# Group 0 of a paged attention: new values and first probabilities ahead of the next keys, casts for group 2 sooner, and one division of group 1 behind its maxima

**Profile.** One profiled execution on the slowest core, in us unless ns is written; L12 is line 12 of the kernel. 1 busy time (PEld: TensorE's weight loads), 2 busy tenths in 40 slices (PEclk: granted clock), 3 DMA queues, 4 the chain that ended last, 5 costly groups with the idle time before them and its releaser, 6 DMA issues.

```text
span 202.8 us, 3574 instructions; the slowest of 8 cores (200.0 to 202.8 us)
## 1 busy us (share of the span) xinstructions
PE 191.7 (95%) x1121; PEld 153.4 (76%) x1121; DVE 144.9 (71%) x386; ACT 117.6 (58%) x351; POOL 108.0 (53%) x129
## 2 busy tenths in 40 slices
PE   7469999999996999999999999999999999999994
PEld 6369544598795697698689869868986986877993
DVE  1720498426987789787998798799879887868441
ACT  2111399606485679557757765775776579474400
POOL 4202563586208683893698189359818935570000
PEclk9879999999999999999999999999999999999999
DMA  5699999569999958144350805535000500500001
GB/s 104 195 288 340 304 346 324 187 212 261 262 289 334 318 221 288 43 191 162 148 204 14 303 11 200 167 145 191 19 0 6 200 0 3 179 29 2 3 0 52
DMA packets 6356, 33.19 MB, mean 164 GB/s; under 512 B 1313, under 2 KB 1825, under 8 KB 3778
## 3 DMA queue, kind: packets, MB, share of 16 engines
q1 hardware_dynamic: 4898, 27.72, 40.9%
q0 software_dynamic: 1440, 5.24, 8.2%
HBM read 32.70 MB, written 0.26 MB: 163 GB/s over the span
## 4 chain that ended last, share of the span: by engine, by line
PE 82%; ACT 6%; DMA 6%; DVE 2%; another core or an unknown queue 1%; POOL 1%; issue 1%; ACTq 0%
PE bank L1411 12%; PE pair L1427 10%; ACT p L865 6%; PE bank L1374 6%; PE pair L1359 5%; PE pair L1355 5%; PE pair L1356 5%; DMA lw<-in_adapters,rows 4%; PE bank L1283 3%; PE bank L1284 3%; PE bank L1287 3%; PE pair L1374 3%; PE bank L1205 2%; PE pair L1455 2%; PE pair L1143 2%; PE bank L1395 2%
## 5 line engine op out<-in xcount | busy, mean ns | idle before, releaser
L365 POOL TENSOR_TENSOR wg_l<-w_raw,wg_h 128x768 fp32r<-128x768 f32 x24 | 43.9, 1863 | 1.8 <-DVE wg_h L575 1.3
L969 ACT ACTIVATE prob<-prob,stats 128x640 f32<-128x640 f32 x32 | 26.6, 832 | 11.6 <-DVE stats L663 11.6
L663 DVE CUSTOM_DVE_ANT_0 prob<-pair,key_mask,stats 128x640 f32<-128x640 f32 x32 | 28.1, 878 | 5.8 <-PE pair L1359 5.8
L392 POOL TENSOR_TENSOR qk<-qk,qk_sin 128x512 f32<-128x512 f32 x7 | 8.9, 1279 | 28.1 <-DVE qk_sin L591 28.0
L1427 PE MATMUL pair<-wo_w,OT 128*128 128x512 f32 x48 | 21.6, 592 | 0.0
L1355 PE MATMUL pair<-KT_h,QT_h 128*128 128x320 f32 x64 | 20.4, 319 | 0.0
L1359 PE MATMUL pair<-KT_h,QT_l 128*128 128x320 f32 x64 | 19.9, 310 | 0.1
L1356 PE MATMUL pair<-KT_l,QT_h 128*128 128x320 f32 x64 | 19.8, 309 | 0.0
L977 ACT ACTIVATE PT_h<-bank 128x512 fp32r<-128x512 f32 x26 | 15.4, 598 | 5.9 <-PE bank L1374 5.9
L402 POOL TENSOR_TENSOR V_l<-v_raw,V_h 128x512 fp32r<-128x512 f32 x8 | 11.7, 1467 | 12.0 <-ACT V_h L957 12.0
L675 DVE TENSOR_SCALAR prob<-prob,stats 128x640 f32<-128x640 f32 (+2 forms) x33 | 17.9, 565 | 0.3
(11 more groups left out here) (227 smaller groups left out, 509.7 us busy)
## 6 DMA issues: line engine op xcount, KB each, us to landing
w_raw<-in_w_qkv SPq DMA_DIRECT2D x8, 1536.0 KB, 8.7
wo_w<-in_w_o SPq DMA_DIRECT2D x8, 1024.0 KB, 5.9
wa<-in_w_qkv SPq DMA_DIRECT2D x4, 384.0 KB, 9.5
la<-in_lora_a SPq DMA_DIRECT2D x1, 1024.0 KB, 12.3
wo<-in_w_o SPq DMA_DIRECT2D x1, 1024.0 KB, 21.0
kern<-in_lora_b SPq DMA_DIRECT2D x1, 1024.0 KB
kern<-in_ffn_kernel SPq DMA_DIRECT2D x1, 1024.0 KB
xT<-in_x_t SPq DMA_DIRECT2D x1, 256.0 KB, 3.2
```

Source lines behind the costliest of these rows:

```text
L365: e.tensor_tensor(lo, raw, f32(hi), ALU.subtract).then_inc(ev("lo_w"), 1)
L663: e.tensor_tensor_reduce(out=prob[:, h, :].rearrange("p (a k) -> p a k", a=2), in0=pair[h % 2][:, :, 0:KEYS // 2], in1=key_mask[:, :].rear ...
L969: e.activation(prob[:, h, :], prob[:, h, :], ACT.Exp, bias=nm2[:, h:h + 1], scale=-1.0, accum_out=sum2[:, h:h + 1]).then_inc(ev("ac_exp2"), 1)
```

**Timings so far.**

| what | value |
|---|---|
| median of 3 runs | 204.92 us |
| the profiled execution | 204.62 us, span 202.8 us (core 1; cores 200.0 to 202.8) |
| busy: PE, DVE, ACT, POOL | 191.7, 144.9, 117.6, 108.0 us |
| the chain that ended last | PE 82%, ACT 6%, DMA 6%, DVE 2%, POOL 1% |
| PE busy in 60 to 64 us, 64 to 68 us, 68 to 72 us | 2.68, 3.75, 3.85 us of 4 |
| PE busy in 72 to 92 us | 20.0 of 20 us |
| granted clock in all these stretches | 1.00 |

**Reference program.**

```python
x = x + attn1(cond(x, weight, adapter_ids), wq, wk, wv, wo)     # phase 1
x = x + ffn(attn2(x, ...), ...)                                 # phase 2

def attn2(x, ...):                      # per row: 128 tokens, 32 query heads, 8 key heads, D = 128
    q, k, v = x @ Wq.T, x @ Wk.T, x @ Wv.T
    q, k = rope(rmsnorm(q, q_norm_w)), rope(rmsnorm(k, k_norm_w))
    k_all = concat([k_cache[block_table], k])    # 512 cached keys and 128 new ones
    v_all = concat([v_cache[block_table], v])
    probs = softmax(where(valid, q @ k_all.T / sqrt(D), -1e30))
    return (probs @ v_all) @ Wo.T
```

**Modification.** On DVE in `first_group`, the new low values and the rotation of the next key (`new_v_low(1)`, `rope_k(1)`) come first, then `pT2_low(0, 0)`, and `cached_kT_low(1)` only then; the cast `split_weight(2, 2)` moves from behind `pT2_low(0, 4)` to behind `rope_q(1)`. On ACT `pT2_high(0, 0)` goes ahead of `cached_kT_high(1)`, and the cast `split_weight(2, 1)` to between `pT2_high(0, 2)` and `pT2_high(0, 3)`. On PE `factor_b_sum(0)` moves behind `pv(0, 0)` and `p2T(0, 3)`, and `pv` waits for the low cached values (`po_vl`) at its second product instead of its first. In group 1 alone, the division of head 0 comes behind the fourth maximum and the third reciprocal.

```diff
@@ probabilities(i), DVE
-                norm2(i, 0)
+                if i != 1:
+                    norm2(i, 0)
                 max2(i, 2)
                 inverse2(i, 1)
                 max2(i, 3)
                 inverse2(i, 2)
+                if i == 1:
+                    norm2(i, 0)
                 norm2(i, 1)
@@ first_group(), DVE
                 split_weight(2, 0)
-                cached_kT_low(1)
-                pT2_low(0, 0)
                 new_v_low(1)
                 rope_k(1)
+                pT2_low(0, 0)
+                cached_kT_low(1)
                 pT2_low(0, 1)
 
                 rope_q(1)
+                split_weight(2, 2)
                 pT2_low(0, 2)
                 pT2_low(0, 3)
                 scale_k(1)
                 pT2_low(0, 4)
-                split_weight(2, 2)
@@ first_group(), ACT
                 v_high(0)
+                pT2_high(0, 0)
                 cached_kT_high(1)
-                pT2_high(0, 0)
                 log_mean(1)
                 rstd_guess(1)
                 pT2_high(0, 1)
                 pT2_high(0, 2)
+                split_weight(2, 1)
                 pT2_high(0, 3)
...
                 new_kT_high(1)
-                split_weight(2, 1)
                 split_weight(2, 3)
@@ pv(i, c), PE
                     e.wait_ge(ev("dv_vn"), j)
-                    e.wait_ge(ev("po_vl"), i + 1)
                 e.wait_ge(ev("ac_pt"), n + 1)
                 for m, (v, p) in enumerate(pv_parts(i, c)):
+                    if (c, m) == (0, 1):
+                        e.wait_ge(ev("po_vl"), i + 1)
@@ first_group(), PE
                 x1_back()
-                factor_b_sum(0)
                 pv(0, 0)
                 p2T(0, 3)
+                factor_b_sum(0)
                 pv(0, 1)
```

**Estimate beforehand.** The prediction took TensorE to bound phase 2, with GpSimd's sum of the rotated halves limiting the handover gain. Its terms: 0.9 - 0.2 + 0.1 = 0.8 us, 204.92 - 0.8 = 204.1 us, range 203.4 to 204.8.

**Effect.** The kernel now needs 0.61% less time.

The changed kernel takes 203.97 us against 205.21 us before (medians of 16 runs each); the ratio of the two is 0.9939, with a 95% interval from 0.9914 to 0.9964, which is 1.25 us less (205.21 x 0.0061), between 0.7 and 1.8 us. A second comparison of the same two kernels gave 204.33 against 204.74 us, ratio 0.9969 (0.9943 to 0.9996), 0.63 us less. The ratios, and what is called less or more behind them, rest on the fast executions alone and the medians on all of them, so a ratio is not the quotient of the medians beside it.

What follows compares the result with a forecast made beforehand.

Steps and rivals of the forecast that it cites:

- this mechanism: Handover from group 0 to 1: new values, rotated key and first probabilities ready earlier, first product about 62.1 instead of 64.25 us.
- 204.92 us for the kernel before: Whole kernel: the starting time from which the forecast subtracted 0.8 us to reach 204.1 us.
- the 1.07 and 0.51 us that TensorE stood idle: Handover from group 0 to 1: TensorE waits for low cached keys (1.07) and rotated new key (0.51); both removed.
- cap the gain at 0.9 us: Group 1's query transposes, at 68.78 us, need GpSimd's sum of rotated halves at 67.85 us: gain 0.9 us at most.
- the cast that now falls beside GpSimd's Newton steps: VectorE's cast for group 2 at the handover: a Newton step takes 0.50 instead of 0.20 us; 0.2 us taken off.
- worth 0.1 us: Group 1: head 0's division no longer before the third maximum; TensorE waits there for the last division by hardly 0.1 us.
- way to 205.1 us: Casts hold GpSimd longer, division collides with its split of values; group 1 no sooner, its transposes later; no separate chance.
- the scores follow the queries at the same distance: Group 1: scores follow the query transposes through ScalarE and VectorE at an unchanged distance; no size given.
- the saved time reach the end: Phase 2, 72 to 92 us: TensorE is busy without a gap, so savings ahead of it should reach the end.
- 5.6 us after the transposes of x1: Handover: TensorE arrives at group 1's query transposes about 67.1 us and waits for GpSimd's sum at 67.85 us.

**Why the prediction was right, and what it missed.**

**What the change is worth.** The main cause of the gain is the new order of VectorE's and ScalarE's work at the handover from group 0 to group 1. On VectorE the new values and the rotated key go ahead of the low cached keys, and on ScalarE the first probabilities go ahead of the high cached keys, so TensorE's first value product starts 0.36 us behind the transposes of x1 (62.67 - 62.31) instead of 2.76 us (64.25 - 61.49). VectorE and ScalarE by time before, core 1:

```profile
62.32 0.69 DVE L653 TENSOR_TENSOR KT_l<-pair,KT_h 128x512 fp32r<-128x512 f32 x1 [1.14 <-ACT KT_h L937]
...
63.92 0.28 DVE L623 TENSOR_TENSOR qk_sin<-bank,tabs 128x128 f32<-128x128 f32 x1
```

```profile
62.18 0.59 ACT L977 ACTIVATE PT_h<-bank 128x512 fp32r<-128x512 f32 x1
```

The same two results after, core 6:

```profile
61.80 0.28 DVE L623 TENSOR_TENSOR qk_sin<-bank,tabs 128x128 f32<-128x128 f32 x1
```

```profile
61.74 0.63 ACT L980 ACTIVATE PT_h<-bank 128x512 fp32r<-128x512 f32 x1
```

VectorE was through with the rotated key 2.71 us behind the start of the transposes of x1 (63.92 + 0.28 - 61.49) and is now through with it before that (61.80 + 0.28 against 62.31); the high part of the first probabilities was ready 1.28 us behind it (62.18 + 0.59 - 61.49) and is now ready 0.06 us behind it (61.74 + 0.63 - 62.31). With this new order of group 0 alone, TensorE's two small moves included, the handover, from the transposes of x1 to those of group 1's queries, falls from 7.29 to 6.43 us, and the kernel takes 203.74 us against 204.41 us. With TensorE's moves alone it gets slower, 206.32 us. What VectorE's order would give without ScalarE's was not measured; by an estimate from the rows above, with ScalarE as before, the first product could then have started no sooner than 1.28 us behind the transposes of x1.

The forecast of 204.1 us with 0.8 us less named this mechanism; measured were 203.97 us, and 1.25 and 0.63 us less in two comparisons. Added up from the traces, the cores whose weights came in time gain 0.50 to 0.75 us (0.44 to 0.69 at the handover, 0.09 in group 1, 0.03 given back), save one. That the time itself came within 0.13 us is in part luck: the forecast set out from 204.92 us for the kernel before, of which 16 executions gave 205.21 us. The forecast gave 0.60 to a change within 0.5% and 0.36 to a larger gain; the first ratio, 0.9939, lies in the less likely one, its interval, 0.9914 to 0.9964, reaches across the line, and the second ratio, 0.9969, lies within 0.5%.

**Not all of the removed wait is kept.** The forecast said that the 1.07 and 0.51 us that TensorE stood idle would go, and that GpSimd's sum of the rotated queries would cap the gain at 0.9 us. The first product does come 2.40 us sooner, and the trace shows this cap: TensorE idle for 0.41 us in front of the query transposes, released by GpSimd. With GpSimd's first weight split moved behind that sum in the changed kernel, the handover falls further to 6.03 us and the kernel takes 202.94 us against 204.41 us. With the casts out of GpSimd's way the cap lies at 6.43 us, 0.86 us under the old handover.

**The casts.** The forecast took off 0.2 us for the cast that now falls beside GpSimd's Newton steps. It costs 0.17 us on some cores and 0.42 us on others, by which step it meets. VectorE and then GpSimd by time on core 2 of the changed kernel:

```profile
62.08 0.55 DVE L575 CAST wg_h<-w_raw 128x768 fp32r<-128x768 f32 x1
```

```profile
62.07 0.61 POOL L379 TENSOR_TENSOR stats<-stats 128x5 f32<-128x5 f32 x1
62.76 0.20 POOL L381 TENSOR_TENSOR stats<-stats 128x5 f32<-128x5 f32 x1
```

The step that begins with the cast lasts until the cast is over, 0.61 us; the next, with no cast beside it, takes 0.20 us. The Trainium skill, "GPSIMD Engine Reference", section "Specifications", says that GpSimd shares its SBUF interfaces with VectorE and is in contention with instructions of VectorE that run in a two-port performance mode or have two SBUF inputs; these rows agree that the two engines hold each other up, and the mode of the cast, which has one SBUF input, stands in no row. The sooner casts bring nothing that shows in return: without them the handover is 6.43 us, group 1 takes the same 8.94 to 8.96 us, and the kernel takes 203.53 us where the whole change takes 204.33 us, a difference within the intervals of the two.

**The division in group 1.** The forecast held it to be worth 0.1 us, since TensorE was held by it for hardly more. Group 1, from the third product of its scores to its first output product, shrinks by 0.09 us (9.04 to 8.95) with the division moved alone as well as with the rest, and alone the time does not move measurably (ratio 0.999). The forecast's way to 205.1 us, with the division colliding with GpSimd's split of the values, did not come: beside that split the first two divisions take 1.26 us, while before the first alone took 1.19 us beside a split of weights.

**The rest of the way.** The forecast let the scores follow the queries at the same distance, and the saved time reach the end. From the query transposes to the third product of the scores the distance grew by 0.03 us (2.07 to 2.10), and from the first output product of group 1 to the end every core takes 122.8 to 123.2 us in all kernels.

**What the forecast had wrong.** It let TensorE reach the query transposes 5.6 us after the transposes of x1 and then wait 0.8 us. TensorE needs 6.03 us, as the changed kernel with GpSimd's split out of the way shows, and so waits 0.57 us (6.60 - 6.03; the 0.41 us of the row count from the modelled end of the last product). Two pieces make its way longer than it was. The second value product needs the low cached values from GpSimd and starts 0.63 us behind the first (63.30 - 62.67) instead of 0.34 us (64.59 - 64.25 before), and the factor sum, moved out of the gap, takes 0.73 us between products. How the forecast came to its 5.6 us it does not say. Under GpSimd's cap this cost nothing, but it is what a better kernel would meet next. PE before, core 1:

```profile
64.59 0.40 PE L1411 MATMUL bank<-PT_h,V_l 128*128 128x512 f32 x1
```

It also took the weights of group 2 as landed, as they nearly were on the core that it read (its cast waited 0.62 us for them). In most of the eight traces they come late on one or two of the eight cores, in one trace on four, in one on none, and VectorE's cast, which waits for them, stands ahead of the new values in both orders. VectorE by time on core 1 after, then on core 5 before:

```profile
58.61 1.30 DVE L575 CAST wg_h<-w_raw 128x768 fp32r<-128x768 f32 x1 [1.54 <-DMA w_raw<-in_w_qkv]
```

```profile
59.57 0.56 DVE L575 CAST wg_h<-w_raw 128x768 fp32r<-128x768 f32 x1 [3.87 <-DMA w_raw<-in_w_qkv]
```

The first has a handover of 7.39 us instead of 6.60, the second 10.80 us instead of 7.29, in part because the granted clock fell to 0.50 behind the long wait. The new order loses less with weights that land as late as the transposes of x1 begin: 7.39 to 7.41 us after, 7.72 us with the old order and the moved division. Before, such a core was early in phase 1 (its x1 transposes began at 57.19 us, the others' at 58.67 to 61.49 us) and not the slowest. Yet in three of the seven traces that have such cores one of them was the slowest: 201.9 us with a handover of 9.69 us in the second trace of the whole change, 201.6 us with 9.51 us in that of the new order alone, and 202.8 us with 11.02 us in that without the casts. So the time of the kernel is often set by a core on which late weights hold VectorE, and there the gain is not the one added up above. How much of the difference between 0.63 and 1.25 us comes from that, and how much is plain spread of the times, stays open.

**What to carry to other kernels.**

When a wait in front of the busiest engine is taken away, follow every other input of its next few steps back to where it is made: here a third engine, busy for half of the span only, ran a gapless row of steps that set what was left to gain, and moving a weight split of 1.83 us behind the sum that TensorE waited for took another 0.6 us from the handover. Look at every core too: the slowest core of one trace had its weights almost in time and hid a wait that made another core's handover 3.5 us longer. Order an engine's work by who waits for it, and keep work that nobody wants yet, such as casts for the next group, off the moments when it slows another engine on the chain, as the cast did with GpSimd's steps. A filler that is moved out of a gap lengthens the gap and can cost more than its own length: TensorE's factor sum of 0.6 us cost 0.75 us, and 2.3 us on the cores whose clock fell as well.

**What the runs showed of the hardware.**

In the eight traces the granted clock of TensorE fell to half behind gaps of 1.96 to 3.49 us at the handover on eight cores, and did not fall behind gaps of 2.16 to 2.61 us on five others. Core 5 of the kernel before, whose weights came late, by stretches of 2 us (busy times of the engines, then the granted clock):

```profile
58.00:60.00 2.00, 0.00 (x0) 0.00 (x0) 0.43 (x1) 1.84 (x5) 0.12 (x1) 1.00 0.97 340
60.00:62.00 2.00, 0.62 (x3) 0.17 (x3) 2.00 (x7) 0.00 (x0) 1.79 (x1) 0.95 1.05 337
62.00:64.00 2.00, 2.00 (x6) 1.60 (x7) 2.00 (x4) 0.00 (x0) 1.50 (x8) 0.50 1.12 335
64.00:66.00 2.00, 2.00 (x11) 1.55 (x10) 1.17 (x3) 0.60 (x1) 1.49 (x2) 0.69 0.92 314
```

TensorE was idle for 3.09 us, and soon after its work began again it ran at 0.50 of its clock, that is 1.2 instead of 2.4 GHz, until it rose again between 64 and 66 us. The Trainium skill, "TensorE: Matmul & The Clock Gate", section "What's actually happening", knows the same two levels and says that the gate's window runs free of the kernel; the trace agrees on the levels. With TensorE's moves alone two cores had the same gap, 2.17 and 2.16 us, and only the second fell: on it the factor sum took 1.06 us instead of 0.62 us and the handover 9.55 instead of 8.03 us. So a gap of a given length does not by itself tell whether the clock falls.

Contention runs both ways. In the changed kernel with GpSimd's weight split behind its sum, VectorE's scaling of 128x128 values takes 0.28 us on core 3 and 1.97 us on core 4, where it starts 0.01 us behind GpSimd's weight split. A cast of 128x768 values on VectorE takes 0.55 us where no step of GpSimd lies beside it, and 1.30 us beside GpSimd's split of the values (the row at 58.61 us above).
